# Moving a block's second-norm and routing chores three or four steps later

## The diff under test

The second norm's scaling, its turning, the gate logits, the choice of the expert, the ranks and the places stand three or four steps later, on ScalarE, TensorE and VectorE alike. The chores ahead of them keep their steps. The loop is cut at step 46 instead of 42.

```diff
-    TURN = (PAIRS - 1) * KT + 3
+    TURN = (PAIRS - 1) * KT + 7
...
# ScalarE, behind(blk, k)
                 if k in (16, 17):
                     scale_outputs(blk, range((k - 16) * 2, (k - 16) * 2 + 2))
-                if k in (25, 26):
-                    scale_x1(blk, range((k - 25) * 2, (k - 25) * 2 + 2))
-                if k in (30, 32):
-                    keep_x2T(blk, (k - 30) // 2)
-                if k == 37:
+                if k in (28, 29):
+                    scale_x1(blk, range((k - 28) * 2, (k - 28) * 2 + 2))
+                if k in (34, 36):
+                    keep_x2T(blk, (k - 34) // 2)
+                if k == 41:
                     gate_exps(blk)
...
# TensorE, behind(blk, k)
-                if k in (27, 29):
-                    turn_x2(blk, (k - 27) // 2)
-                if k == 33:
+                if k in (31, 33):
+                    turn_x2(blk, (k - 31) // 2)
+                if k == 37:
                     logits(blk)
-                if k == 37:
+                if k == 41:
                     ranks(blk)
...
# VectorE, behind(blk, k)
                 if k == 22:
                     x1_factor(blk)
-                if k == 35:
+                if k == 39:
                     choose(blk)
-                if k == 40:
+                if k == 44:
                     place(blk)
```

## The program it belongs to

```
x = layernorm(x); x = stable_layernorm(x, g_norm)
q = l2norm(x @ Wq) * q_scale              # 2048 x 512, 8 heads of 64
k, v = split(context @ Wkv)               # 1601 x 512 each, a null key and value in front
k = l2norm(k) * k_scale
attn = softmax(q @ k.T * 8)               # 8 heads, 2048 x 1602
y = stable_layernorm((attn @ v) @ Wo, g_out)
x1 = x_in + tanh(g_xattn) * y

xn2 = layernorm(x1)                       # the second norm
gates = softmax((xn2 @ w_red) @ wg_n.T)   # 2048 x 8
e = argmax(gates); s = max(gates)
o = gelu(xn2 @ W1[e] + b1[e]) @ W2[e] + b2[e]
out = x1 + tanh(g_ffn) * s * o
```

## Where the time went without the edit

| what | before |
|---|---|
| median of 3 runs | 656.05 us (654.91 to 659.74) |
| the profiled execution: its own time, its span | 655.23 us, 653.3 us |
| TensorE busy | 605.5 us, 93% of the span |
| VectorE busy | 469.3 us, 72% |
| ScalarE busy | 386.5 us, 59% |
| TensorE idle before score products (L780), behind ScalarE's exponentials (L591) | 8.8 us |
| ScalarE idle before the second norm's scaling (L605), behind VectorE (L1253) | 30.7 us, 4 times |
| TensorE in the chain that ended last | 86% |

### Profiler output for the unedited kernel

The page is one execution under the profiler, slowest core; times in us unless marked ns, Lnnn a source line. Parts: engine busy times, 40 slices in busy tenths (PEclk is TensorE's granted clock), DMA queues, the critical chain, the costliest instruction groups (busy, mean ns, idle before and its releaser), DMA issues.

```text
span 653.3 us, 10816 instructions
## 1 busy us (share of the span) xinstructions
PE 605.5 (93%) x3471; PEld 283.7 (43%) x3472; DVE 469.3 (72%) x736; ACT 386.5 (59%) x532; POOL 178.4 (27%) x196
## 2 busy tenths in 40 slices
PE   5999999999999997999999899999899944899995
PEld 3454454333332522433442243352233423699995
DVE  1788899868888688689869589967878864233332
ACT  1477988776667376567556666637566311466652
POOL 0988997000000063020025102006202022022222
PEclk9999999999999998999999799999799965999999
DMA  8700000000000000005000001200003996333220
GB/s 223 253 2 0 2 1 2 1 17 16 17 2 18 9 8 17 2 35 181 9 16 16 0 16 76 69 0 0 0 0 105 340 326 262 105 105 102 81 87 22
DMA packets 25416, 41.54 MB, mean 64 GB/s; under 512 B 3077, under 2 KB 11494, under 8 KB 25256
## 3 DMA queue, kind: packets, MB, share of 16 engines
q1 hardware_dynamic: 21646, 34.60, 16.6%
q0 software_dynamic: 2384, 6.31, 2.7%
q10 hardware_dynamic: 1354, 0.23, 0.2%
HBM read 20.89 MB, written 18.02 MB: 60 GB/s over the span
## 4 chain that ended last, share of the span: by engine, by line
PE 86%; DVE 5%; issue 3%; ACT 2%; DMA 2%; POOL 1%; POOLq 0%; DVEq 0%; ACTq 0%; SPq 0%
PE bank L794 30%; PE pairbank L780 22%; PE bank L982 6%; PE pairbank L991 6%; PE bank L812 3%; PE pairbank L726 3%; PE pairbank L727 3%; PE bank L805 2%; PE pairbank L736 2%; PE pairbank L737 2%; PE bank L752 2%; PE bank L834 1%; ACT region L591 1%; DMA q_later<-in_ctx 1%; PE bank L825 1%
## 5 line engine op out<-in xcount | busy, mean ns | idle before, releaser
L591 ACT ACTIVATE region<-pairbank,key_bias,sim_scale 128x1024 f32<-128x1024 f32 (+1 forms) x208 | 240.6, 1200 | 137.1 <-PE pairbank L780 135.4
L1191 DVE TENSOR_TENSOR region<-region 128x1024 f32<-128x1024 f32 (+1 forms) x176 | 219.7, 1248 | 44.0 <-ACT region L591 37.7
L794 PE MATMUL bank<-region,v 128*64 128x512 f32 (+1 forms) x832 | 205.9, 616 | 0.1
L780 PE MATMUL pairbank<-q_now,kT 64*128 64x512 f16 (+1 forms) x1248 | 157.2, 383 | 8.9 <-ACT region L591 8.8
L780 PEld LDWEIGHTS pairbank<-q_now,kT 64*128 64x128 f16 (+1 forms) x1248 | 52.6, 95 | 131.0 <-ACT region L591 64.8
L794 PEld LDWEIGHTS bank<-region,v 128*64 128x64 f32 (+1 forms) x832 | 51.2, 138 | 106.0 <-issue 105.7
L496 POOL TENSOR_TENSOR st_w<-st_w,minus_half 128x4 f32<-128x4 f32 x4 | 4.1, 1033 | 222.5 <-DVE st_w L1231 222.5
L1196 DVE RECIPROCAL region<-bank 128x512 f32<-128x512 f32 x15 | 50.2, 3350 | 0.0
L515 POOL DMA_INDIRECT tokens_by_expert<-rows,slot_i x16 | 17.6, 1100 | 107.2 <-DVE rows L1294 73.0
L982 PE MATMUL bank<-region 128*128 128x128 f32 x368 | 45.0, 275 | 1.2 <-DVE region L1413 0.6
L982 PEld LDWEIGHTS bank<-region 128*128 128x128 f32 x368 | 44.5, 192 | 2.7 <-issue 1.6
(11 more groups left out here) (215 smaller groups left out, 733.1 us busy)
## 6 DMA issues: line engine op xcount, KB each, us to landing
tokens_by_expert<-empty_rows SPq DMA_DIRECT2D x8, 1285.0 KB, 16.5
region<-tokens_by_expert SPq DMA_DIRECT2D x23, 257.0 KB, 2.7
q_now<-q_later SPq DMA_DIRECT2D x12, 256.0 KB, 2.2
rows<-in_x SPq DMA_DIRECT2D x4, 512.0 KB, 9.8
w_first<-in_L_ffn_W SPq DMA_DIRECT2D x1, 2048.0 KB, 13.1
q_later<-in_L_ffn_W SPq DMA_DIRECT2D x1, 2048.0 KB, 7.4
kT<-in_L_ffn_W SPq DMA_DIRECT2D x2, 1024.0 KB, 14.7
q_later<-in_L_ffn_W SPq DMA_DIRECT2D x1, 1024.0 KB, 5.0
```

What stands on the lines that cost most here:

```text
L591: act.activation(probs[k % NP][0:r, :], pairbank[k % 2][0:r, :], ACT.Exp, bias=key_bias[0:r, kt:kt + 1], scale=sim_scale[0:r, :]).then_inc ...
L780: last = pe.matmul(pairbank[k % 2][0:r, i * QB:(i + 1) * QB], kT[channels, pair, of_key, kt * P:kt * P + r], q_now[channels, 2 * pair + of ...
L794: last = pe.matmul(bank[pair % 2][i * D:(i + 1) * D, :], v[0:r, kt, h * D:(h + 1) * D], probs[k % NP][0:r, i * QB:(i + 1) * QB], start=(kt ...
L1191: dve.tensor_tensor(acc[0:r, :], acc[0:r, :], probs[k % NP][0:r, :], ALU.add).then_inc(psum_added, 1)
```

## Forecast, written ahead of the run

TensorE was taken to pace the attention stage. From 656.05 us, 4 us of idle time and 7.7 us of slow clock came off and 1 us for late fills was added: 645.3 us; predicted 645.5 us, range 639 to 654.

## Timing with the edit

The kernel now needs 1.4% less time.

The changed kernel took 646.64 us in the median of 4 runs (646.0 to 648.98) beside 655.62 us of the kernel before (median of 4, 654.91 to 659.74): a ratio of 0.9861, 95% interval 0.9829 to 0.9894, so 1.4% faster.

A forecast was written before the change was run, and what follows sets the result against it.

The forecast's parts named there:

- The idle time at the scores: TensorE idle before two half groups of score products: 2.9 to 1.6 us a block, gaining about 4 us in all.
- the exponential of step 26: On ScalarE, starts 1.2 us earlier, not 3.2 us, since VectorE's late sums of steps 22 to 25 are still needed.
- The lower clock: TensorE's slow products behind the idle pieces in three blocks: the clock stays up, giving 7.7 us more.
- The pieces of the scaling between the moved steps: ScalarE's scaling at steps 28 and 29: TensorE still waits 0.2 us there.
- The late fills of the expert rows: Third block's places about 6.5 us later, with the row fills; weights end near 555 us; cost 1 us.
- the danger that the forecast named: Clock still falls; late fills push scatters, weights and first tiles back 5 us or more; 657 us; no separate chance given.
- This step of the sum: The whole kernel's sum, 656.05 - 4 - 7.7 + 1 = 645.3 us, whose only cost was the 1 us for late fills.

The follow-up runs named there:

- the first four experiments: Scaling put back (1.0046) and routing two steps earlier (0.9845), in the changed kernel; loop cut alone (1.0019) and wait filled (0.9882), in the kernel before; timed together.

## Review

### Why the prediction came out as it did

The main cause of the measured outcome is that ScalarE no longer does the second norm's scaling at steps 25 and 26, in front of exponentials that TensorE needs. Putting those two steps back alone, in the changed kernel, lengthened the stretch with the three blocks of chores by 11.55 us and brought the kernel from 0.9861 to 1.0046 of the time before. The scaling's gain has two parts, each told below: about 7.3 us of TensorE's products that no longer run at the lower clock, and 4.5 us of TensorE's idle time. The forecast was 645.5 us, the kernel took 646.64 us (655.62 before).

- **The idle time at the scores, forecast to fall from 2.9 to 1.6 us a block, about 4 us in all.** It fell to 0.94 and 0.44 us, 1.4 us a block; over the kernel from 8.8 to 4.3 us. The reasoning held: the exponential of step 26 was said to start 1.2 us earlier, and not by the full 3.2 us that ScalarE waited for the second norm's factor, because the exponentials of steps 26 to 29 also need buffers that VectorE's running sums free, and these sums come late out of a reciprocal of 3.35 us. In the profile after, ScalarE waits 3.13 us at that place, now for the sums, and the exponential starts 1.62 us behind the start of TensorE's value products of steps 24 and 25, where it was 2.73 us: 1.1 us earlier. With half of that reciprocal left out, TensorE's idle time behind ScalarE went from 4.3 to 0.2 us.
- **The lower clock, forecast to vanish and give 7.7 us.** In the kernel before, the granted clock averaged 0.62 in the 8 us around the third block's waits, a mixture of the two levels, 1.2 and 2.4 GHz; after the change the windows of the attention stage show 1.00, and the eight value products take 1.94 us instead of 3.68. Filling the 2.03 us wait of the kernel before with useless products, nothing else changed, shortened the same stretch by 6.2 us; with the 1.1 us by which its second waits grew, the clock was worth about 7.3 us. The Trainium skill, TensorE: Matmul & The Clock Gate, section "What's actually happening", says that the clock is halved by default and released by recent activity of the engine. The products at half speed right behind the idle time, and their full speed once it was filled, agree with that.
- **The pieces of the scaling between the moved steps, forecast at 0.2 us a block.** The twelve score products there take 1.54 instead of 1.47 us; it is 0.1 us a block.
- **The late fills of the expert rows, forecast to cost 1 us.** This term was 0 in the profile of the changed kernel. The fills did come later, by 5.4 us in the program's own time, but the last load behind them landed at 543.4 us and the first tile was asked for at 547.0. TensorE's wait for that tile was 1.25 us, and 1.32 before. The margin was thin, and the danger that the forecast named is real: with the scaling put back and the fills just as late, the last load landed at 558.1 us, the last scatter (issued at 554.2) took 5.65 us instead of 3.20, and TensorE waited 4.21 us for the first tile. How much of that is the lateness stays open, since with only the cut of the loop moved, and the fills not late, the wait was 2.1 us.
- **What was left out: the later choice of the expert and places on VectorE.** This step of the sum failed: it had no term for them. VectorE is free for 4.2 us ahead of the late places, then has 2.6 us of them right in front of the sums and the reciprocal that close the block. TensorE waited 1.43 us for its last sums instead of 0.57, and a wait of 0.18 us that the kernel before did not have appeared near the end of another block. With only the scaling put back, the rest of the change cost 1.74 us; with turning, gate logits, choice, ranks and places two steps earlier in the changed kernel, 1.28 us returned.

The forecast is 1.1 us from the median, partly by luck: its two errors, a cost of 1 us that this profile does not have and one of 1.7 us that was missing, nearly cancel. By the trace the account is 11.55 us gained by the scaling, 1.74 lost by the rest of the change, 0.6 us more ahead of the chores and 0.2 us less behind them: 9.4 us of span. These stretches are read from one profile of each kernel.

### What to carry to other kernels

When an engine waits for a value, look at what the next instruction behind it waits for before the full wait is counted as gain: here 3.2 us of wait held less than half of that, since a second value from the same late engine was due anyway. TensorE's time right behind an idle piece belongs to that piece: 8.8 us of idle time carried about 7.3 us that slow products cost. Shortening the waits gave that back and half of the idle time too; filling them with useless products gave back only the slow products' part. And when a group of chores is moved to free one engine, move only what has to move: the chores that were carried along filled the last steps of the block on another engine.

### What the runs showed of the hardware

The lower clock came in all three blocks of the kernel before (0.79, 0.63 and 0.62 of full speed, each averaged over 8 us), where TensorE idled for about 2.0 us and then for 0.6 to 1.25 us. It came in none of the changed kernel's blocks, where the pieces were 0.94 and 0.44 us, and in none of the kernel before with its first wait filled, where only one of 1.25 us was left. The Trainium skill, Perfetto Trace Analysis, section "Matmul Optimizations", advises that "matmuls execute back-to-back in batches" because the engine's power follows its use. The granted clock agrees here: in an engine that is 93% busy it fell behind idle pieces of 2 us.

The stretch from the last products of the output projection (L957) to the end, whose instructions no edit touched, took between 130.2 and 134.9 us in the profiles. One difference is TensorE's wait for the first tile, 1.2 to 4.2 us. Another is when the clock comes back at the start of the feed-forward stage. These are two 5 us windows of the kernel with only the cut moved (the granted clock is the number behind the five engines):

```profile
560.00:565.00 5.00, 4.13 (x22) 3.77 (x23) 0.58 (x2) 1.78 (x3) 0.00 (x0) 0.63 0.71 214
565.00:570.00 5.00, 5.00 (x26) 4.79 (x26) 0.42 (x1) 3.63 (x11) 0.00 (x0) 0.69 0.00 0
```

and the same windows of the kernel before, whose first tile was turned at almost the same time (559.01 against 559.26 us):

```profile
560.00:565.00 5.00, 4.38 (x37) 4.16 (x38) 0.42 (x1) 2.85 (x7) 0.00 (x0) 1.00 0.71 209
565.00:570.00 5.00, 5.00 (x35) 4.64 (x34) 1.76 (x4) 3.90 (x13) 0.97 (x1) 1.00 0.00 0
```

The kernel before spread over 653.4 to 664.1 us in 19 runs while the first four experiments were timed, which is more than the 1.7 us of the smaller cause above. What decides the moment at which the clock returns was not tried.
